# GpSimd's low-half pieces of the key and value weights placed elsewhere, and the output projection put ahead of the last expert

### Which function is being tuned?

```python
def _L0_attn_ref(x, ...):
    h = _layer_norm(x, ln1_g, ln1_b)
    hh = _time_shift(h)
    k = (h * tm_mk + hh * (1 - tm_mk)) @ Wk.T
    v = (h * tm_mv + hh * (1 - tm_mv)) @ Wv.T
    r = (h * tm_mr + hh * (1 - tm_mr)) @ Wr.T
    wkv = _wkv_run(k, v, tm_first, tm_decay)
    x = x + jax.nn.sigmoid(r) * wkv @ Wo.T
    h = _layer_norm(x, ln2_g, ln2_b)
    hh = _time_shift(h)
    kk = (h * cm_mk + hh * (1 - cm_mk)) @ Wkey.T
    kv = jax.nn.silu(kk) @ Wval.T
    sr = jax.nn.sigmoid((h * cm_mr + hh * (1 - cm_mr)) @ Wcr.T)
    return x + sr * kv
...
x = x + 0.5 * _L0_ffn_ref(_layernorm(x), ...)
x = x + _L0_attn_ref(_layernorm(x), ...)
x = x + 0.5 * _L0_ffn_ref(_layernorm(x), ...)
```

### What does the change do?

GpSimd's second key piece waits until the routing weights of pass 1 are combined (`comb_ready`), the third until the gated time-mix product is done (`rwkv_ready`), the fourth follows the layer norm after the time mix. The value pieces come in two pairs, the first behind the low half of the channel mix's input (`key_in_lo_ready`), the second behind `add_x1(0)`. TensorE and ScalarE wait for the number of pieces that they need instead of for all four. On TensorE, `project_out(0)` moves ahead of `expert(1, 10)`, and on VectorE the two `add_time_mix` steps of batch 0 are put around that expert, ahead of `times_comb(1, 7, EC)`.

```diff
--- before.py
+++ after.py
@@ -371,7 +371,7 @@
                     g.tensor_tensor(rstd[:, q, 0, tiles], var_eps[:, q, 0, tiles], minus_half[:, tiles],
                                     ALU.pow).then_inc(rstd_ready, 1)
                     residual_scalars(q, h)
-                if q in LN_OF_MIX:
+                if q in LN_OF_MIX and 1 in halves:
                     g.tensor_tensor(rstd[:, q, 1, :], var_eps[:, q, 1, :], minus_half[:, :],
                                     ALU.pow).then_inc(inner_rstd_ready, 1)
 
@@ -399,13 +399,12 @@
                 g.tensor_tensor(kl[:, cols], key_stage[:, cols], kh[:, cols].bitcast(f32),
                                 ALU.subtract).then_inc(key_w_lo_ready, 1)
 
-            def split_value_weights():
+            def split_value_weights(n):
                 pool.wait_ge(val_hi_ready, 1)
                 vh, vl = (w[:, :, :].rearrange("p m h -> p (m h)") for w in (val_hi, val_lo))
-                for n in range(4):
-                    cols = slice(n * S, (n + 1) * S)
-                    g.tensor_tensor(vl[:, cols], val_stage[:, cols], vh[:, cols].bitcast(f32),
-                                    ALU.subtract).then_inc(val_lo_ready, 1)
+                cols = slice(n * S, (n + 1) * S)
+                g.tensor_tensor(vl[:, cols], val_stage[:, cols], vh[:, cols].bitcast(f32),
+                                ALU.subtract).then_inc(val_lo_ready, 1)
 
             def split_kv_weights():
                 for w in range(2):
@@ -478,16 +477,23 @@
             split_shared(0, 1)
             split_key_weights(0)
             split_shared(1, 0)
+            split_shared(1, 1)
+            pool.wait_ge(comb_ready, 2)
             split_key_weights(1)
-            split_shared(1, 1)
-            split_key_weights(2)
-            split_key_weights(3)
             inv_std(2)
             r_over_b(0)
-            split_value_weights()
+            pool.wait_ge(rwkv_ready, KH)
+            split_key_weights(2)
             inv_std(3)
-            inv_std(4)
+            split_key_weights(3)
+            inv_std(4, [0])
+            pool.wait_ge(key_in_lo_ready, KH)
+            split_value_weights(0)
+            split_value_weights(1)
+            inv_std(4, [1])
             add_x1(0)
+            split_value_weights(2)
+            split_value_weights(3)
             r_over_b(1)
             inv_std(5)
             add_channel_mix(0)
@@ -541,8 +547,7 @@
             def keep_inner_norm(q):
 
                 b = BLOCK_OF_LN[q]
-                if b == 0:
-                    act.wait_ge(key_w_lo_ready, 4)
+                act.wait_ge(key_w_lo_ready, 2 if b == 0 else 4)
                 act.wait_ge(offset_ready, b + 1)
                 for t in range(T):
                     a(X2[:, b, t, :], X1[:, b, t, :], ACT.Identity, bias=offset[:, b, t:t + 1],
@@ -1131,10 +1136,11 @@
             rwkv_part(0, [0])
             expert(1, 8)
             rwkv_part(0, [1])
-            experts(1, 9, EC)
+            expert(1, 9)
+            add_time_mix(0, 0)
+            expert(1, 10)
+            add_time_mix(0, 1)
             times_comb(1, 7, EC)
-            add_time_mix(0, 0)
-            add_time_mix(0, 1)
             norm(3, X2)
             finish_ffn(1, 0)
             take_delta()
@@ -1397,6 +1403,8 @@
             def key(b, i):
                 n = STEP["key", b, i]
                 if b == 0 and i == 0:
+                    pe.wait_ge(key_w_lo_ready, 3)
+                if b == 0 and i == 2:
                     pe.wait_ge(key_w_lo_ready, 4)
                 pe.wait_ge(key_in_lo_ready, KH * (b + 1))
                 for side in range(2):
@@ -1406,9 +1414,10 @@
                                   lambda k: actT_hi[:, b, k, :], lambda k: actT_lo[:, b, k, :]).then_inc(ring_filled, 1)
 
             def value(b, i):
+                if b == 0:
+                    pe.wait_ge(val_lo_ready, i + 1)
                 if i == 0:
                     if b == 0:
-                        pe.wait_ge(val_lo_ready, 4)
                         pe.wait_ge(ffn_done, 4)
                     else:
                         pe.wait_ge(y_ready, 2)
@@ -1468,8 +1477,9 @@
             expert(1, 7)
             rkv(1, 0)
             rkv(2, 0)
-            experts(1, 8, EC)
+            experts(1, 8, 10)
             project_out(0)
+            expert(1, 10)
             down_shared(1)
             down(1, 0)
             transpose_ln(3)
```

### Where does the old version spend its time?

One profiled execution on the slowest core, in us unless ns is written; L12 is line 12 of the kernel. 1 busy time (PEld: TensorE's weight loads), 2 busy tenths in 40 slices (PEclk: granted clock), 3 DMA queues, 4 the chain that ended last, 5 costly groups with the idle time before them and its releaser, 6 DMA issues.

```text
span 205.0 us, 3087 instructions
## 1 busy us (share of the span) xinstructions
PE 184.7 (90%) x1023; PEld 132.1 (64%) x1030; DVE 163.7 (80%) x373; ACT 119.2 (58%) x213; POOL 68.6 (33%) x93
## 2 busy tenths in 40 slices
PE   7799799879898897999999999999998698999893
PEld 2355448744364696879487897898994244883492
DVE  3678887998999999789958998558859985967941
ACT  2458898648899502555796252637854498519500
POOL 3906496933006942250013201372026700500000
PEclk9969999999999999999999999999999999999999
DMA  6997860000000000000000000000000000011002
GB/s 175 303 235 159 298 267 5 2 0 0 3 0 0 2 3 0 0 0 3 0 0 0 0 3 0 3 0 3 0 0 0 0 0 3 0 53 54 0 0 102
DMA packets 4335, 8.59 MB, mean 42 GB/s; under 512 B 480, under 2 KB 2656, under 8 KB 4064
## 3 DMA queue, kind: packets, MB, share of 16 engines
q1 hardware_dynamic: 3312, 6.16, 8.2%
q0 software_dynamic: 720, 2.16, 5.5%
q10 hardware_dynamic: 288, 0.08, 0.2%
HBM read 9.51 MB, written 1.05 MB: 52 GB/s over the span
## 4 chain that ended last, share of the span: by engine, by line
PE 57%; DVE 19%; issue 10%; ACT 9%; POOL 2%; DMA 2%; ACTq 0%; DVEq 0%; POOLq 0%
PE bank L1291 16%; PE bank L1302 9%; PE bank L1346 7%; PE bank L1423 7%; PE bank L1392 4%; PE bank L1380 4%; PE bank L1365 4%; DVE inner L911 4%; PE bank L1333 3%; PE bank L1261 3%; ACT sig_bf L592 2%; DVE stats L818 2%; DVE silu_lo L1043 2%; DMA X<-in_x 2%; DVE e_inv L919 1%
## 5 line engine op out<-in xcount | busy, mean ns | idle before, releaser
L1302 PE MATMUL bank<-actT_bf,expert_gu 128*128 128x512 bf16 x169 | 43.4, 390 | 8.7 <-DVE inner L911 3.4
L1302 PEld LDWEIGHTS bank<-actT_bf,expert_gu 128*128 128x128 bf16 x176 | 15.3, 99 | 32.7 <-DVE inner L911 10.4
L911 DVE TENSOR_TENSOR inner<-sig_bf,bank 128x512 bf16<-128x512 bf16 x44 | 29.7, 682 | 7.7 <-ACT sig_bf L592 6.3
L592 ACT ACTIVATE sig_bf<-bank 128x512 bf16<-128x512 f32 x44 | 25.9, 597 | 10.8 <-PE bank L1302 5.8
L371 POOL TENSOR_TENSOR rstd<-var_eps,minus_half 128x2 f32<-128x2 f32 x16 | 12.1, 758 | 36.0 <-DVE var_eps L835 24.1
L1346 PE MATMUL bank<-expert_down,inner 128*128 128x256 bf16 x176 | 20.4, 273 | 0.0
L1423 PE MATMUL bank<-val_hi,silu_hi 128*128 128x256 f32 x64 | 18.4, 287 | 0.1
L1346 PEld LDWEIGHTS bank<-expert_down,inner 128*128 128x128 bf16 x176 | 16.8, 98 | 2.0
L1423 PE MATMUL bank<-val_lo,silu_hi 128*128 128x256 f32 x64 | 18.1, 283 | 0.0
L1423 PE MATMUL bank<-val_hi,silu_lo 128*128 128x256 f32 x64 | 18.1, 283 | 0.0
L1034 DVE TENSOR_TENSOR inner<-inner,bank 128x512 f32<-128x512 f32 x16 | 10.4, 682 | 7.0 <-ACT inner L666 7.0
(11 more groups left out here) (136 smaller groups left out, 442.2 us busy)
## 6 DMA issues: line engine op xcount, KB each, us to landing
expert_gu<-in_expert_gu POOLq DMA_DIRECT2D x3, 384.0 KB, 7.0
X<-in_key SPq DMA_DIRECT2D x1, 1024.0 KB, 5.0
val_stage<-in_val SPq DMA_DIRECT2D x1, 1024.0 KB, 8.0
result<-X SPq DMA_DIRECT2D x4, 256.0 KB, 2.1
expert_down<-in_expert_down POOLq DMA_DIRECT2D x1, 704.0 KB, 10.3
X<-in_x SPq DMA_DIRECT2D x2, 256.0 KB, 3.3
X<-in_x SPq DMA_DIRECT2D x1, 512.0 KB, 8.0
ww_rel<-in_rkv SPq DMA_DIRECT2D x1, 512.0 KB, 6.0
```

The lines of the kernel that those rows point to most:

```text
L592: a(sig_bf[:, n % 2, :], ring_bank(n, 0)[:, :], ACT.Sigmoid).then_inc(act_read_ring, 1)
L911: v.tensor_tensor(inner[:, c, :], sig_bf[:, n % 2, :], ring_bank(n, 1)[:, :], ALU.mult).then_inc(dve_read_ring, 1)
L1302: last = mm(ring_bank(n, side)[:, :], expert_gu[:, c, side, k, :], actT_bf[:, j % 2, k, :], start=(k == 0), stop=(k == KH - 1))
```

### How fast was the old version?

| what | before |
|---|---|
| time, median of 3 runs | 206.89 us (206.26 to 209.14) |
| time of the profiled execution | 206.84 us |
| span of the profile | 205.0 us |
| TensorE matmuls busy | 184.7 us (90%) |
| VectorE busy | 163.7 us (80%) |
| ScalarE busy | 119.2 us (58%) |
| GpSimd busy | 68.6 us (33%) |
| mean granted TensorE clock | 0.992 |
| chain that ended last: TensorE / VectorE / ScalarE / GpSimd | 57% / 19% / 9% / 2% |

### What was expected?

The prediction took VectorE's list, in turns with TensorE, to bound the kernel where the change acts. Its terms, 1.4 us less, 0.8 more and 0.7 more, summed to 0.1 us more, so no change: 207.0 us, range 205.0 to 209.0.

### Did it help?

The kernel now needs 1.6% more time.

| what | before | after |
|---|---|---|
| time, median | 206.93 us (206.26 to 209.14, 4 runs) | 210.00 us (209.13 to 210.66, 4 runs) |
| ratio after/before, 95% interval | | 1.0162 (1.0127 to 1.0197) |
| time of the profiled execution | 206.84 us | 210.66 us |
| span of the profile | 205.0 us | 208.8 us |
| TensorE / VectorE / ScalarE / GpSimd busy | 184.7 / 163.7 / 119.2 / 68.6 us | 186.0 / 165.5 / 119.4 / 67.7 us |

What follows compares the result with a forecast made beforehand.

Steps and rivals of the forecast that it cites:

- Routing weights: Pass 1: small product from 0.76 to 0.2 us, spread to 512 columns from 1.67 to 0.75; 1.4 us less, on the path.
- Output projection: Projection starts 0.8 us earlier, but 1.03 us of last expert and 0.6 us of waiting follow it; 0.8 us more.
- the first time-mix product: Ahead of the output projection: without value pieces beside it, this VectorE product comes 0.3 us earlier.
- Value pieces: Around the residual addition, two before and two after: addition ends about 0.6 us later; with some collision, 0.7 us more.
- some collision with the later pieces: VectorE's first silu split and normalizing beside the two value pieces after the residual addition; included in 0.7 us more.
- The last two terms: Output projection, 0.8 us more, and value pieces around the residual addition, 0.7 us more.
- The strongest way to the other side: VectorE slack appears, last expert delays nothing, value-piece loss vanishes: 204.7 us, 202.5 with downstream waits; chance 0.05 (faster by over 2%).
- the third term: Value pieces around the residual addition, beside VectorE's first silu split and norm: 0.7 us more.

### Why was the prediction wrong?

The main cause of the slowdown is twofold, and each half was shown by taking it away alone. The value pieces placed late stand beside VectorE's first silu split and norm of the channel mix and cost 2.86 us: with all four moved earlier the kernel took 207.75 us instead of 210.00, and the split pair went from 3.97 back to 2.05 us. The new order of projection and last expert costs 2.1 us: with the old order back the kernel took 207.93 us. Against them stands a gain of 1.90 us on the way to the output projection, mostly from routing weights that no longer run beside GpSimd's work. The sum of these stages, +3.1 us, agrees with the measured 3.07.

The prediction had three terms, -1.4, +0.8 and +0.7 us, and said 207.0 us.

- Routing weights, forecast at 1.4 us less: right. The two stretched steps went from 0.76 and 1.67 us to 0.19 and 0.69, and the spreading on TensorE came 1.45 us sooner.
- Output projection, forecast at 0.8 us more: the mechanism was right, the size was off by 0.85. The projection starts only when the time-mix product is there, and the last expert comes out of that wait and stands behind it. Forecast were 1.6 us for the expert and the late weighting against 0.8 gained; measured are 2.1 (0.86 up to the next shared projection, 1.24 behind it, of which 0.79 is a wait for the weighting) against 0.45. The 0.3 us expected from the first time-mix product did not come: it took 1.67 us in both traces, for GpSimd's own part of that product runs beside it, not a value piece.
- Value pieces, forecast at 0.7 us more: the step that failed. It counted the later end of the residual addition (0.6 us) and 0.1 for "some collision with the later pieces". Measured: 2.86 us, of which the silu pair took 1.92 us and the norm 0.98, as read from their own rows. The addition did end 0.82 us later, near what was forecast; the collision with the two pieces behind it, sized at 0.1 us, was the other 2.0. GpSimd's list had become one block of 10 us, two pieces, two roots, the addition and two more pieces, and VectorE met it with the very kind of steps that stretch. The prediction had a price in its rows, half a microsecond for a step with two operands from SBUF beside a value piece (1.15 us instead of 0.65), but did not multiply it by the split and the norm tiles that stand beside the second pair of pieces.

The last two terms together account for the miss: 0.85 us at the projection and 2.16 at the value pieces (2.86 - 0.7).

That these steps block one another, and do not merely share speed, is seen in the 128 x 2 variance step: 0.17 us before, 1.00 us after, ending 0.02 us behind the end of the first pair of value pieces. VectorE's product with one operand from PSUM stayed at 0.69 us beside the residual addition on GpSimd. The Trainium skill, page SBUF — State Buffer, section Who interferes with whom, states such a lock: a VectorE instruction with two SBUF inputs contends with a GpSimd instruction that reads SBUF, one in a mode that uses both ports contends with GpSimd, and whichever issues first holds the shared ports for its whole length while the other fully blocks. The trace agrees with the blocking, by the numbers of this paragraph; in which mode the variance step and the norm tiles ran, no row shows.

The lower granted clock in the profile after (0.72 over the projection, 5.27 us instead of 3.69) is not the cause of the slowdown: the trace of before has a stretch at 0.72 as well, near its start, and at a mean clock of 0.998 or more the one such execution of the changed kernel took 209.13 us against a median of 205.98 for the kernel before. Eight unused products put into the wait ahead of the projection left the time at 209.99 us.

The strongest way to the other side, 202.5 us, asked that the order delay nothing and the third term vanish. With the old order back and the value pieces moved earlier, together, the kernel took 207.14 us: the value pieces need 5 to 6 us of GpSimd beside a VectorE that is hardly ever idle, and in that place they gave back 1.6 of the 1.9 us. So the two losses were each shown by one run, but their sum rests on the stages: no run took both away without a new collision.

### What carries over to other kernels?

When GpSimd work is moved, list the VectorE steps that will run beside its new place and price each one that reads twice from SBUF or normalizes there; each can wait for the end of a GpSimd instruction, as the variance step here did (1.00 us instead of 0.17). Moving the value pieces off such a stretch paid where VectorE was idle at the new place (207.75 us instead of 210.00), and cost 1.6 us where the old order left VectorE no gap there. Work that fills a wait on the way can be free where it is; once the last expert stood behind what was waited for, it cost 0.86 us ahead of the next projection and, through its weighting, more behind it.

### What was not expected of the hardware?

One execution's stretch at the lower clock falls in different places: near the start in the profiled execution of before, at the output projection in that of the changed kernel, where it cost 1.58 us, and some executions have none (a mean clock of 1.000 and 205.78 us before, against 207.09 at 0.991). A wait of 2.24 us ahead of the projection went with the lower clock in one trace, and one of 2.22 us in the same place did not in another.
